# Turned first products and fixed weight buffers in the expert loops; attention by position with its context products made beforehand

## The diff under test

- In both expert loops the first product is turned: pieces of 128 weight columns are stationary and the token tile moves, so that the hidden layer comes out with features on partitions, and its 2 or 4 turns per step fall away. The weights of the step's expert are first copied by VectorE from the register's address into one of two fixed buffers. Biases leave TensorE: b1 comes in with the ReLU (now four activations of 128 columns), b2 with VectorE's addition that clears the output. The score of the first loop now scales the tile's rows ahead of their turn (ScalarE). The loops are one step shorter in depth.
- In the attention by position, `a` and the product of the context with its half of W_c are made in the first mixture and at the end of the attention before it; the softmax is divided by its sum ahead of the turn, its Gauss factor is applied as the turned weights are cleared, and context, its turn and its own product with W_c give way to one product that adds up in PSUM with the other half. Score banks are doubled. VectorE makes half of the normalised rows.
- The gate's exponentials, sum and reciprocal of the first mixture come earlier. The down weights of the first expert loop are loaded after the attention by position.

```diff
-        hb, hT, act2 = kbd, Pt, sc2
-        b1r = maskR[0:3, :]
-        b2r = sb("b2r", [3, NE * D], BF16)
-        b2l = sb("b2l", [64, 3, 16])
-        b2b = sb("b2b", [64, 3, 16], BF16)
+        hT, act2 = Pt, sc2
+        IN_COLS = [512, 512 + TPC]
+        w_tile = [KT[:, IN_COLS[1] * i:IN_COLS[1] * i + IN_COLS[1]] for i in range(2)]
+        b2_all = KT[:, 2 * IN_COLS[1]:2 * IN_COLS[1] + NE * D]
...
+        psW = [psS[0], psO[0]]
+        psC = [psS[1], psP[0]]
...
-                    if live(1):
-                        v.wait_ge(s2_ready, k)
-                        wait_reuse(v, e2_ready, TPC * (k - 2))
-                        v.tensor_reduce(nmx[r][:, :], psS[0][:, :].rearrange("p (t l) -> p t l", l=128), AX.X, ALU.max,
+                    if live(2):
+                        v.wait_ge(s2_ready, k - 1)
+                        wait_reuse(v, e2_ready, TPC * (k - 3))
+                        v.tensor_reduce(nmx[s][:, :], psW[s][:, :].rearrange("p (t l) -> p t l", l=128), AX.X, ALU.max,
                                         negate=True).then_inc(nmx_ready, 1)
                     if live(0):
-                        wait_reuse(v, s2_ready, k - 1)
-                        wait_reuse(v, x2_copied, k - 1)
-                        xt_evac(4, k, u)
-                        v.wait_ge(a_in_psum, k + 1)
-                        v.tensor_copy(KT[:, bass.ds(k * CHUNK, CHUNK)], psP[0][:, :]).then_inc(a_ready, 1)
+                        normalise_half(4, k, u)
...
+                    if live(1):
+                        wait_reuse(v, x2_in_psum, k - 2)
+                        xt_evac(4, k - 1, r)
                     if live(2):
                         v.wait_ge(e2_ready, TPC * (k - 1))
                         v.reciprocal(den[s][:, 1, :], den[s][:, 0, :]).then_inc(rd2_ready, 1)
                         v.wait_ge(rd2_ready, k - 1)
-                        v.wait_ge(cx_in_psum, k - 1)
-                        wait_reuse(v, cx_turned, k - 3)
-                        v.tensor_tensor(cx[s][:, :].rearrange("p (t d) -> p t d", d=D),
-                                        psO[0][:, :].rearrange("p (t d) -> p t d", d=D),
-                                        den[s][:, 1, :].unsqueeze(2).broadcast_to([128, TPC, D]), ALU.mult).then_inc(cx_ready, 1)
+                        p = sc2[s][:, :].rearrange("p (t l) -> p t l", l=128)
+                        v.tensor_tensor(p, p, den[s][:, 1, :].unsqueeze(2).broadcast_to([128, TPC, 128]), ALU.mult).then_inc(p2_ready, 1)
+                v.wait_ge(norm_ready, 2 * 4 + 2)
                 pipeline(v, CHUNKS, 2, 5, step)
...
+                experts = [v.alloc_register(f"expert_w{m}{i}") for i in range(4)]
+                expert = lambda i: v.snap(experts[i], min_val=0, max_val=NE - 1)
+                cols = IN_COLS[m]
+                if m == 0:
+                    v.wait_ge(sh_up, 2 * CHUNKS)
+                    v.wait_ge(experts_loaded, 16 * 5)
+                else:
+                    v.wait_ge(staged, 2 * units_before[4])
+                    v.wait_ge(experts_loaded, 16 * (5 + 2 * NE))
+                    v.wait_ge(b2_loaded, 16)
                 def expert_step(k, turn, u, live):
                     s = u % 2
+                    if live(3):
+                        e_back = expert((u + 1) % 4)
+                    if live(0):
+                        v.reg_load(experts[u % 4], slot_e[0:1, bass.ds(k, 1)])
+                        if m == 0:
+                            wait_reuse(v, e_hidden, before + k - 1)
+                        else:
+                            wait_reuse(v, e_h, before + k - 1)
+                        v.tensor_copy(w_tile[s][:, 0:cols], wv[:, bass.ds(expert(u % 4) * cols, cols)]).then_inc(e_weights, 1)
+                    if m == 1 and live(3):
+                        us = (u + 5) % 8
+                        v.wait_ge(e_out, before + k - 2)
+                        if us % 4 == 0:
+                            wait_reuse(v, rows_out[us // 4], 64 * (tiles // 8) + 64 * (turn - (1 if u < 3 else 0)))
+                        v.tensor_tensor(ys[us // 4][:, 128 * (us % 4):128 * (us % 4) + 128], psO[(s + 1) % 2][:, 0:128],
+                                        b2_all[:, bass.ds(e_back * D, D)], ALU.add).then_inc(e_y, 1)
                     if u % 4 == 3 and live(0):
 
                         v.wait_ge(e_turned, before + k + 1)
...
                         v.wait_ge(e_turned, before + k + 1)
                         wait_reuse(v, e_hidden, before + k - 1)
                         v.tensor_copy(xT[s], (psT, psY)[s][:, 0:128]).then_inc(e_xT, 1)
-                    if live(1):
+                    if m == 0 and live(1):
                         r = (s + 1) % 2
-                        if m == 0:
-                            v.wait_ge(e_act, before + k)
-                            wait_reuse(v, e_hturned, before + k - 2)
-                            score = by_row(xl[(u + 7) % 8 // 4], m)[:, (u + 3) % 4, D + 1:D + 2]
-                            v.scalar_tensor_tensor(hb[r][:, 0:F], psS[r][:, F:2 * F], score, act2[r][:, 0:F],
-                                                   ALU.mult, ALU.mult).then_inc(e_h, 1)
-                    if live(2):
-                        v.wait_ge(e_hturned, before + k - 1)
-                        wait_reuse(v, e_out, before + k - 3)
-                        v.tensor_copy(hT[s][:, 0:F], psP[s][:, 0:F]).then_inc(e_hT, 1)
-                pipeline(v, tiles, 8, 2, expert_step)
+                        v.wait_ge(e_act, before + k)
+                        wait_reuse(v, e_out, before + k - 2)
+                        v.tensor_tensor(hT[r][:, 0:F], act2[r][:, 0:F], psS[r][:, F:2 * F], ALU.mult).then_inc(e_h, 1)
+                pipeline(v, tiles, 8, 1 if m == 0 else 3, expert_step)
...
+            def take_a(c):
+                act.wait_ge(a_in_psum, c + 1)
+                act.activation(KT[:, c * CHUNK:c * CHUNK + CHUNK], psP[c % 2][:, :], ACT.Copy).then_inc(a_ready, 1)
+            def take_z(c):
+                act.wait_ge(z_in_psum, c + 1)
+                act.activation(ctx_mixed[:, c * CHUNK:c * CHUNK + CHUNK], psP[c % 2][:, :], ACT.Copy).then_inc(z_ready, 1)
...
                     if live(4):
-                        act.wait_ge(cx_turned, k - 3)
-                        wait_reuse(act, c_in_psum, k - 5)
-                        act.activation(cxT[s][:, :], psP[1][:, :], ACT.Copy).then_inc(cxT_ready, 1)
+                        act.wait_ge(c_in_psum, k - 3)
+                        wait_reuse(act, x_updated, TILES * 4 + TPC * (k - 5))
+                        act.activation(th[s][:, :], psC[s][:, :], ACT.Tanh).then_inc(th_ready, 1)
+                    if live(0):
+                        normalise(4, k, u)
                     if live(3):
                         act.wait_ge(at_turned, k - 2)
-                        wait_reuse(act, cx_in_psum, k - 4)
-                        act.activation(at2[r][:, :], psO[1][:, :], ACT.Copy).then_inc(at_ready, 1)
+                        wait_reuse(act, c_in_psum, k - 4)
+                        for t in range(TPC):
+                            act.activation(at2[r][:, 128 * t:128 * t + 128], psO[1][:, 128 * t:128 * t + 128], ACT.Copy,
+                                           scale=gcols[:, 1, bass.ds((k - 3) * TPC + t, 1)]).then_inc(at_ready, 1)
...

                 pipeline(act, CHUNKS, 2, 4, step)
...
-                def expert_step(k, turn, u, live):
+                def swish_step(k, turn, u, live):
                     s = u % 2
-                    if live(1):
-                        r = (s + 1) % 2
-                        act.wait_ge(e_hidden, before + k)
-                        if m == 0:
-                            wait_reuse(act, e_h, before + k - 2)
-                            score = by_row(xl[(u + 7) % 8 // 4], m)[:, (u + 3) % 4, D + 1:D + 2]
-                            act.activation(act2[r][:, 0:F], psS[r][:, 0:F], ACT.Silu, scale=score).then_inc(e_act, 1)
-                        else:
-                            wait_reuse(act, e_hturned, before + k - 2)
-                            act.activation(hb[r][:, 0:F], psS[r][:, 0:F], ACT.Relu).then_inc(e_h, 1)
+                    if live(0):
+                        if u % 4 == 0:
+                            act.wait_ge(tiles_loaded[u // 4], 64 * (turn + 1))
+                        x_tile = by_row(xl[u // 4], 0)[:, u % 4, :]
+                        act.activation(x_tile[:, 0:D], x_tile[:, 0:D], ACT.Copy, scale=x_tile[:, D + 1:D + 2]).then_inc(e_scaled, 1)
+                    if live(2):
+                        act.wait_ge(e_hidden, k - 1)
+                        wait_reuse(act, e_h, k - 3)
+                        act.activation(act2[s][:, 0:F], psS[s][:, 0:F], ACT.Silu).then_inc(e_act, 1)
...
+                def relu_step(k, turn, u, live):
+                    s = u % 2
+                    act.wait_ge(e_hidden, before + k + 1)
+                    wait_reuse(act, e_out, before + k - 1)
```

(152 more changed lines are left out.)

104 lines of the change are left out of this document (43 added, 61 removed).

## The computation

```python
# L2_xcond: enc = ctx_1024, dec = layernorm(x); mask and gauss depend on the key position
score = jnp.einsum('nqh,hk,nlk->nql', dec, W_a, enc)
score = jnp.where(mask[:, None, :], -1e9, score)
align = jax.nn.softmax(score, axis=2) * gauss[:, None, :]
context = jnp.einsum('nql,nlh->nqh', align, enc)
x = x + jnp.tanh(jnp.concatenate([context, dec], axis=2) @ W_c.T)
# L2_ffn: one of 8 experts per token, and one shared expert
top_id = jnp.argmax(x @ gate_w, axis=-1)
xs = x * jax.nn.sigmoid(jnp.max(x @ gate_w, axis=-1, keepdims=True))
y = (jax.nn.silu(xs @ rt_gate[e]) * (xs @ rt_up[e])) @ rt_down[e]     # e = top_id, width 256
# L3_ffn: one of 8 experts per token, argmax of x @ Wr.T + br
h = jax.nn.relu(x @ W1[e].T + b1[e])                                  # width 512
y = h @ W2[e].T + b2[e]
```

## Where the time went without the edit

| what | value |
| --- | --- |
| time before, median of 3 | 1217.31 us (1216.68 to 1227.26) |
| profiled execution: time, span | 1223.49 us, 1221.7 us |
| busy over the span: PE, DVE, ACT, POOL | 84%, 62%, 47%, 31% |
| PE busy in 620 to 680 us (attention by position) | 50.7 of 60 us, clock 1.00 |
| PE busy in 590 to 620 us (end of the first mixture) | 11.5 of 30 us, clock 0.60 |
| PE busy in 770 to 830 us (first expert loop) | 55.0 of 60 us, clock 1.00 |
| PE busy in 1090 to 1180 us (last expert loop) | 90.0 of 90 us, clock 1.00 |
| second bias product of the last loop, L2172 | 9.0 us busy, x40 |
| turns of a tile's rows, L2143, two groups | 24.9 us busy, x80 |
| SiLU half step, L1695; product with it, L1406 | 474 ns; 484 ns (first loop) |
| ScalarE in 585 to 690 us: exponentials with their sums (L1641, 8 chunks); tanh (L1648); normalising 32 tiles (L1454) | 17.8 us; 4.8 us; 13.1 us |

### One profiled run, no edit

The page is one execution under the profiler, slowest core; times in us unless marked ns, Lnnn a source line. Parts: engine busy times, 40 slices in busy tenths (PEclk is TensorE's granted clock), DMA queues, the critical chain, the costliest instruction groups (busy, mean ns, idle before and its releaser), DMA issues. The chain is left out here.

```text
span 1221.7 us, 32674 instructions
## 1 busy us (share of the span) xinstructions
PE 1027.9 (84%) x12628; PEld 718.9 (59%) x12629; DVE 759.6 (62%) x1607; ACT 573.9 (47%) x1093; POOL 377.7 (31%) x414
## 2 busy tenths in 40 slices
PE   5699998888999889998188969999489988879993
PEld 3367774556667557776077655555257776536662
DVE  5778875578886678887645524553878864423332
ACT  2656655635556646663564512334346754112221
POOL 5043303253330133322000342447043342413331
PEclk8899999899999999999599979999799977789997
DMA  7599910000000000023000011223001111011115
GB/s 219 169 334 307 303 47 1 6 4 2 2 3 2 2 1 3 2 67 121 0 1 1 20 36 33 68 64 95 2 19 37 47 40 40 29 42 48 39 39 150
DMA packets 83888, 74.70 MB, mean 61 GB/s; under 512 B 8304, under 2 KB 78128, under 8 KB 83760
## 3 DMA queue, kind: packets, MB, share of 16 engines
q1 hardware_dynamic: 78480, 63.10, 18.2%
q0 software_dynamic: 4608, 9.50, 2.3%
q10 hardware_dynamic: 672, 0.27, 0.1%
HBM read 26.00 MB, written 46.59 MB: 59 GB/s over the span
## 5 line engine op out<-in xcount | busy, mean ns | idle before, releaser
L1530 ACT ACTIVATE P_t<-ps_pt 128x512 f32<-128x512 f32 x256 | 146.3, 596 | 146.3 <-PE ps_pt L1825 133.7
L1839 PE MATMUL psT<-VB,P_t 128*64 128x18 f32 x4096 | 170.0, 216 | 31.8 <-ACT P_t L1530 21.6
L1839 PEld LDWEIGHTS psT<-VB,P_t 128*64 128x64 f32 x4096 | 144.2, 140 | 71.5 <-ACT P_t L1530 49.7
L925 DVE TENSOR_REDUCE mx<-ps_sc 128x16 f32<-128x1024 f32 x128 | 150.2, 1215 | 21.0 <-PE ps_sc L1813 17.9
L1825 PE MATMUL ps_pt<-cst,work 128*128 128x128 f32 x1024 | 155.7, 286 | 0.8 <-issue 0.8
L936 DVE TENSOR_TENSOR work<-ps_sc,mx 128x1024 f32<-128x1024 f32 x128 | 150.2, 1215 | 0.0
L1493 ACT ACTIVATE work<-work 128x1024 f32<-128x1024 f32 x128 | 128.2, 1049 | 34.4 <-DVE work L936 34.1
L746 POOL DMA_INDIRECT ys_dram<-work,to_row x80 | 76.4, 955 | 156.6 <-ACT work L1705 122.2
L1825 PEld LDWEIGHTS ps_pt<-cst,work 128*128 128x128 f32 x1024 | 115.8, 145 | 6.5 <-ACT work L1493 1.5
L619 POOL TENSOR_TENSOR kbh<-KT,cst 128x512 f32<-128x512 f32 x64 | 65.2, 1039 | 141.3 <-PE ps_sc L1813 107.0
L619 POOL TENSOR_TENSOR rt<-KT,cst 128x512 f32<-128x512 f32 x64 | 65.4, 1043 | 119.9 <-PE ps_sc L1813 119.9
(11 more groups left out here) (337 smaller groups left out, 1791.4 us busy)
## 6 DMA issues: line engine op xcount, KB each, us to landing
xs_dram<-slots SPq DMA_DIRECT2D x1, 17160.0 KB, 58.0
xs_dram<-slots SPq DMA_DIRECT2D x1, 17028.0 KB, 119.5
QT<-ys_dram SPq DMA_DIRECT2D x8, 512.0 KB, 6.0
work<-xs_dram SPq DMA_DIRECT2D x40, 65.0 KB
work<-xs_dram SPq DMA_DIRECT2D x40, 64.5 KB
ctxT<-ctxT_in SPq DMA_DIRECT2D x4, 512.0 KB, 6.3
X<-x_in SPq DMA_DIRECT2D x4, 512.0 KB, 8.1
VB<-L_ffn_W1T_in SPq DMA_DIRECT2D x8, 256.0 KB
```

The lines of the kernel that those rows point to most:

```text
L925: v.tensor_reduce(mx4[:, :, HPR * t:HPR * t + HPR], sc[:, :, HPR * t:HPR * t + HPR], AX.X, ALU.max).then_inc(max_ready, 1)
L1530: act.activation(P_t[:, 512 * c:512 * c + 512], ps_pt[:, 512 * (c % 2):512 * (c % 2) + 512], ACT.Copy).then_inc(p_evac, 1)
L1839: mm = pe.matmul(psT[64 * b:64 * b + 64, 144 * t + 18 * g:144 * t + 18 * g + 18], P_t[:, at:at + 64], VB[:, UNIT * u + 2 * t + b, g, :, :] ...
```

## A guess before measuring

TensorE was taken to bound the last loop, a ring of engines the first, and ScalarE the changed attention by position. Gains of 34 (last loop), 8 (first), 16 (attention) and 3 us sum to 61 us: 1157 us, range 1138 to 1184 us.

## On the chip

Faster: a run takes 5.2% less time than it did.

The changed kernel takes 1159.54 us (median of 10 runs, 1152.36 to 1162.23) against 1221.63 us (10 runs, 1216.05 to 1227.26). The ratio is 0.9481 with a 95% interval of 0.9451 to 0.9512. Its profiled span is 1161.7 us, against 1221.7 us.

The account below looks back on a forecast made before the run.

Parts of the forecast that it names:

- The last loop gains 34 us, steps of 2.1 to 2.2 us.: Last expert loop: TensorE's step falls from 3.0 us to 2.1 or 2.2 us, 34 us over 40 steps.
- The 0.95 us a step: Last expert loop: four turns (0.66 us) and two bias products (0.38 and about 0.2 us), counted 0.95 us for overlap.
- the turned first product: Last expert loop: eight short instructions like those of the second product, about 1.05 us against 0.98 us before.
- The weight copy on VectorE stays off the path.: Last expert loop: copy of 512 columns, 0.69 us at most; with small copies VectorE stays under 1.4 us a step.
- The first loop gains 8 us.: First expert loop: loses two turns a step; ScalarE, VectorE and copy in a ring with TensorE; about 0.2 us a step.
- The attention by position gains 16 us, and the products made beforehand are free.: Attention by position: TensorE loses 23 us, 16 us counted; what replaces it lies in a stretch where TensorE idled.
- ScalarE binds: Attention by position after the change: ScalarE, with four copies and four exponentials per chunk, limits at about 4.7 us a chunk.
- The dropped splitting of the biases and the earlier gate give 3 us.: Outside the loops and the attention by position: earlier gate and dropped splitting of biases together give 3 us.
- The strongest way to the other side: Both expert loops: VectorE's load and copy not overlapped, about 1 us wait a step, near 1248 us; 3% for slower by over 1%.

## Afterwards

### Why the prediction was right

The prediction was 1157 us (1138 to 1184 us) against 1159.54 us measured: 61 us of gain by its sum, 62 us measured. That it came so close is in part luck, since its terms err to both sides: the last loop gave 6.1 us more than its 34 us, the first loop 4.9 us less than its 8 us. The main cause of the gain is the last expert loop: TensorE was its only limit, busy without a gap for 3.07 us a step, and the 17 instructions that are left take 1.90 us. The loop went from 126.9 to 86.8 us, 40.1 us of the 60.0 us that the profiled spans differ by. That it is TensorE's stream, and not the length of the ring through the other engines, was shown by adding instructions that wait for nothing and that nobody waits for: four turns per step made the step 0.43 us longer (loop 97.7 us), two small bf16 products 0.56 us longer (loop 102.8 us). Turns and biases are therefore 0.99 us of the 1.17 us that a step lost. For the biases, 0.19 us of the 0.56 us are the neighbours: either product of eight instructions takes 0.99 us from start to start with a bf16 product behind or ahead of it, and 0.89 us without. The other 0.18 us follow from the starts of the instructions alone; no run shows them by themselves.

- *The last loop gains 34 us, steps of 2.1 to 2.2 us.* Right in mechanism, too small in size: 40.1 us and 1.90 us. The 0.95 us a step that it put down to turns and biases held (0.99 us by the two kernels with them put back). Mis-sized was the rest of the step, the turned first product: it was priced 0.07 us dearer than the wide one (1.05 less 0.98 us), from the busy time of eight instructions in which neighbours overlap. From start to start they take 0.89 us once the bias products are gone (0.99 us with them there), against 0.96 us for the wide product, and the rest of the step came out 0.18 us shorter. With 3.07 us for the step before in place of 3.0 us, that is the 1.17 us lost in place of some 0.9 us.
- *The weight copy on VectorE stays off the path.* Right for the last loop. It takes 445 ns, not the 692 ns that stood as the bound, since that row read PSUM and this copy reads SBUF. The Trainium skill ("VectorE: DVE Perf Modes", sections "The perf-mode tier table (the rule you actually need)" and "Why PSUM operands drop a tier") lets an f32 copy within SBUF run at twice the base rate and one from PSUM at the base rate only. The two rows, 445 ns for 516 columns and 692 ns for 512, agree in direction; the whole instruction is 1.6 times as fast, not twice. With the copy cut to 4 columns the last loop stayed at 1.90 us a step and the whole kernel at a ratio of 0.9472 in place of 0.9481. In the first loop it may cost 1.8 to 3.4 us.
- *The first loop gains 8 us.* Too much: 3.1 us, and 3.8 and 4.7 us in two other executions with the same first loop. The usual step did fall, to between 1.45 and 2.0 us, but once in eight steps the turn after came only 3 to 3.5 us later. One of these stops in the changed kernel's timeline (start us, us, what, idle before):

```profile
781.61 1.06 PE L2180 MATMUL ps_sc<-kbh,KT 128*128 128x128 f32 x8
...
783.19 1.13 PE L2180 MATMUL ps_sc<-kbh,KT 128*128 128x128 f32 x8
...
784.94 0.38 ACT L1703 ACTIVATE work<-ps_sc 128x256 f32<-128x256 f32 x1 [2.67 <-PE ps_sc L2180]
...
785.35 0.42 DVE L1404 TENSOR_TENSOR P_t<-work,ps_sc 128x256 f32<-128x256 f32 x1 [2.49 <-ACT work L1703]
...
785.93 0.71 PE L2188 MATMUL ps_pt<-VB,P_t 128*128 x4 [1.61 <-DVE P_t L1404]
```

  The SiLU at 784.94 us reads the product of 781.61 us, which by the trace had ended at 782.67 us (the ends of products are modelled). Yet ScalarE was not slow: the bracket names TensorE as what released it. The trace's records of the semaphores show TensorE's signals late, the increments by which it tells the other engines that a product is done. That of this product came at 784.91 us, 2.24 us after the end, where the products before it were signalled within 0.02 us; those of the second product and of the turn behind it came at 784.97 and 785.01 us, and that of the next first product at 785.10 us. The other four stops have the same burst of four signals, the first of them 1.6 to 2.2 us late. ScalarE, VectorE and then TensorE itself waited for them. The five stops cost some 7.5 us against a usual step of 1.7 us (five times 3.2 less 1.7 us). After the fourth the granted clock fell to 0.50 from 802.6 to 806.0 us, and that step took 2.88 us, about 1.1 us more than its like. With the weight copy cut to 4 columns four of the five stops stayed, the clock did not fall in the loop, and the loop took 75.4 us. Why TensorE's signals come late stays open. Waiting for code is a rival that no run tests: in this loop the DMA queues of the kind "instruction" moved packets at 750.0, 753.2, 756.5, 763.0 and 790.0 us only, so none during the waits that end at 769.5, 784.9, 800.4 and 816.4 us.
- *The attention by position gains 16 us, and the products made beforehand are free.* The net is right (21.4 less 6.1 us, 15.3 us) and both terms are off, so this too is in part luck. The stretch fell by 21.4 us (66.4 to 45.0 us), of which TensorE's own work is 18.0 us; the rest fits a shorter chain per chunk (tanh follows tanh by 4.2 to 5.0 us in place of 4.8 to 7.4 us), which no run shows by itself. The step that failed is that ScalarE binds: it is busy for 31.95 of 45.00 us, 4.0 us a chunk and not 4.7 us, and from 630 to 650 us it is busy for 15.7 of 20 us and TensorE for 18.6. And the moved work was not free. The first mixture grew by 6.1 us, and by 5.2 to 5.8 us in the four other executions with this part. Of that, 3.3 us lie ahead of its first turn, and the changed kernel's timeline shows how:

```profile
560.55 0.60 ACT L1593 ACTIVATE KT<-ps_sc 128x512 f32<-128x512 f32 x1 [2.52 <-PE ps_sc L2005]
...
563.22 0.60 ACT L1593 ACTIVATE KT<-ps_sc 128x512 f32<-128x512 f32 x1 [0.26 <-PE ps_sc L2005]
563.84 1.28 ACT L1435 ACT_TABLE_LOAD   x1
565.13 0.23 ACT L1435 ACTIVATE lnw<-lnw 128x32 f32<-128x32 f32 x1
565.39 0.35 DVE L826 RECIPROCAL lnw<-lnw 128x32 f32<-128x32 f32 x1 [4.48 <-ACT lnw L1435]
```

  ScalarE first clears four of the moved products and only then loads the activation table for the norm's next step. VectorE waits 4.48 us for that step, and TensorE's first turn waits with it (4.53 us). In the kernel before the same load of 1.28 us ran at 555.96 us, beside the end of the attention, and VectorE waited 0.29 us. With the attention's part alone, and both expert loops as before, the kernel took 0.9856 (0.9800 to 0.9913) of its time before, a gain of 18 us.
- *The dropped splitting of the biases and the earlier gate give 3 us.* Not shown. The stretch between the loops is 3.7 us shorter, but in the kernel that keeps the splitting it is 4.7 us shorter (232.3 against 237.0 us). What the earlier gate gives was not measured by itself.
- *The strongest way to the other side, that VectorE's register load and copy make each step wait 1 us.* It did not happen: VectorE waits for ScalarE ahead of the copy (21.0 us in 60 us) and has time left.

### What to carry to other kernels

Where one engine is busy without a gap, price a change by the starts of its instructions, not by busy shares: in the last loop four turns, 0.44 us from start to start, were worth 0.43 us a step, and the two bias products, 0.37 us from start to start, were worth 0.56 us, since their neighbours took 0.19 us longer beside them. So look at the neighbours' starts too. The eight instructions of the four 128-column pieces (0.89 us, 0.99 us beside a bf16 product) cost about as much as the wide product (0.96 us). If a product's output is turned only to feed the next product, make it turned, even if the stationary operand must first be copied to a fixed place by an engine with slack. Work moved into a stretch where one engine idles still needs the others to clear it, and what they do first can push a table load onto the path: here 6.1 us of the 21.4 us won came back, 3.3 us of them that way.

### What the hardware showed that was not expected

Besides the five stops in the first loop, the changed kernel has one in the last loop, in step 16. The timeline (start us, us, what, idle before):

```profile
1087.60 0.27 PE L2171 MATMUL psT<-cst,work 128*128 128x128 f32 x1
...
1088.16 1.15 PE L2180 MATMUL ps_sc<-kbh,KT 128*128 128x128 f32 x8 [0.29 <-issue]
...
1090.31 2.18 ACT L1719 ACTIVATE P_t<-ps_sc,KT 128x128 f32<-128x128 f32 x8 [4.15 <-PE ps_sc L2180]
...
1091.70 1.17 PE L2188 MATMUL ps_pt<-VB,P_t 128*128 x8 [2.38 <-ACT P_t L1719]
...
1092.87 2.02 PE L2180 MATMUL ps_sc<-kbh,KT 128*128 128x128 f32 x8
...
1094.68 1.74 PE L2188 MATMUL ps_pt<-VB,P_t 128*128 x8
```

ScalarE pauses for 4.15 us, and TensorE idles for 2.38 us. Here too it is TensorE's signal that is late: by the trace the first product of 1085.81 us ended at 1086.87 us (modelled), and its signal came at 1090.29 us, with those of the second product, the turn and the next first product within 0.21 us behind it. TensorE's next sixteen instructions take about twice as long as usual: the granted clock is 1.00 up to 1092 us, 0.53 from 1092.6 to 1096.2 us, near the lower of its levels (1.2 GHz), and 1.00 again from 1096.4 us. The two steps take 5.09 and 3.57 us in place of 1.90 us, about 4.9 us lost. The same stop stands at the same step in the kernel with the copy cut (a step of 4.98 us, a signal 3.31 us late), but the clock did not fall there and the next step took 1.93 us. In the two kernels with more work on TensorE signals are late at that step as well, by up to 1.35 us (turns) and 0.75 us (biases), but the steps of 2.48 and 2.46 us hide nearly all of it. The cause is open. A packet of the DMA queues of the kind "instruction" began at 1086.26 us, during the pause, but none did during the late signals at that step in the kernel with the four turns.

ScalarE takes 370 ns for a ReLU of 128 columns from PSUM with a bias per partition (L1719) and 369 ns for a copy of them with a scale per partition (L1645), against 277 ns for a plain copy of the same size (L1705 in the kernel before). The prediction had counted 1.1 us for the four copies with a scale, 277 ns each.
